# Graph layer in turns of 1,920 edges: register loads, the copy of the sums, the carry and the statistics are placed anew

**Profiler page.** The page is one execution under the profiler, slowest core; times in us unless marked ns, Lnnn a source line. Parts: engine busy times, 40 slices in busy tenths (PEclk is TensorE's granted clock), DMA queues, the critical chain, the costliest instruction groups (busy, mean ns, idle before and its releaser), DMA issues.

```text
span 1243.2 us, 20726 instructions
## 1 busy us (share of the span) xinstructions
PE 971.9 (78%) x6178; PEld 749.8 (60%) x6178; DVE 1091.8 (88%) x1488; ACT 630.8 (51%) x1405; POOL 875.1 (70%) x851
## 2 busy tenths in 40 slices
PE   0006788888888888888888888888888888888894
PEld 0005565766666665767666766657666677667572
DVE  7937799999999999999999999999999989999972
ACT  4502455454545555555545455555545465555543
POOL 6467777777777777777777777777777777777300
PEclk9998899899999999899999899999999989999996
DMA  8351445454444444444544444444544444444300
GB/s 250 152 161 52 136 126 143 120 156 123 141 130 132 136 125 138 122 141 124 151 127 133 125 135 136 124 138 125 154 117 145 134 127 136 125 136 124 100 21 7
DMA packets 173442, 159.53 MB, mean 128 GB/s; under 512 B 19811, under 2 KB 151411, under 8 KB 173411
## 3 DMA queue, kind: packets, MB, share of 16 engines
q1 hardware_dynamic: 146819, 104.66, 28.7%
q0 software_dynamic: 26592, 54.51, 15.7%
HBM read 148.81 MB, written 10.29 MB: 128 GB/s over the span
## 4 chain that ended last, share of the span: by engine, by line
DVE 59%; issue 15%; PE 13%; DVEq 5%; ACT 4%; POOL 3%; DMA 2%; ACTq 0%; SPq 0%; POOLq 0%
DVE zM L751 16%; DVE MM L759 16%; DVE S L780 9%; PE MT L952 5%; POOL S L491 3%; DVE oT L802 3%; PE MT L950 3%; DVE S L775 2%; PE DN L959 2%; PE DN L961 2%; DVEq L852 2%; DVEq L785 2%; DVE st L814 1%; DVE OH L742 1%; ACT MM L511 1%
## 5 line engine op out<-in xcount | busy, mean ns | idle before, releaser
L491 POOL DMA_INDIRECT S<-hn_rows,gidx x831 | 842.6, 1014 | 269.6 <-issue 252.3
L959 PE MATMUL DN<-OH,ex 128*128 128x128 f32 x1662 | 329.2, 280 | 13.7 <-DVE S L780 13.6
L961 PE MATMUL DN<-OH,S 128*128 128x128 f32 x1662 | 325.2, 278 | 0.0
L959 PEld LDWEIGHTS DN<-OH,ex 128*128 128x128 f32 x1662 | 256.8, 195 | 22.4 <-DVE S L780 22.4
L961 PEld LDWEIGHTS DN<-OH,S 128*128 128x128 f32 x1662 | 256.2, 195 | 0.0
L751 DVE TENSOR_TENSOR_SCAN zM<-cap,MM,zM 128x1920 f32<-128x1920 bf16 (+1 forms) x56 | 234.0, 4179 | 9.9 <-PE zM L939 6.1
L952 PE MATMUL MT<-MM,negI 128*128 128x512 f32 (+1 forms) x444 | 232.2, 606 | 0.0
L759 DVE TENSOR_TENSOR_SCAN MM<-cap,zM 128x1920 f32<-128x1920 bf16 (+1 forms) x56 | 230.2, 4110 | 0.0
L565 ACT ACTIVATE ex<-MT 128x512 f32<-128x512 f32 x222 | 120.0, 567 | 141.1 <-PE MT L952 141.1
L950 PEld LDWEIGHTS MT<-ident,MM 128*128 128x128 f32 x831 | 105.6, 149 | 132.9 <-issue 107.8
L939 PE MATMUL zM<-ident,MM 128*128 128x128 f32 x831 | 120.4, 290 | 61.3 <-ACT MM L554 60.6
(11 more groups left out here) (106 smaller groups left out, 869.9 us busy)
## 6 DMA issues: line engine op xcount, KB each, us to landing
S<-in_edge_attr SPq DMA_DIRECT2D x55, 960.0 KB
cap<-cap_row SPq DMA_DIRECT2D x56, 480.2 KB, 3.9
S<-hn_rows,gidx POOLq DMA_INDIRECT x831
xw<-xh_rows SPq DMA_DIRECT2D x56, 64.0 KB, 1.8
hw<-hn_rows SPq DMA_DIRECT2D x56, 64.0 KB
out_rows<-res SPq DMA_DIRECT2D x56, 64.0 KB
S<-in_x SPq DMA_DIRECT2D x4, 768.0 KB, 7.3
xh_rows<-S SPq DMA_DIRECT2D x4, 768.0 KB, 3.9
```

What stands on the lines that cost most here:

```text
L491: gp.indirect_dma_start(S[:, c.row, j, :], None, hn_dram[:, :], bass.IndirectOffsetOnAxis(ap=gidx[:, c.slot, j:j + 1], axis=0)).then_inc(s ...
L959: pe.matmul(DN[:, 0:P], ex[:, c.par, j, :], OH[:, c.par, j, :], start=(j == 0), stop=(j == c.tiles - 1), skip_group_check=True)
L961: ins = pe.matmul(DN[:, P:2 * P], S[:, c.msg, j, :], OH[:, c.par, j, :], start=False, stop=(j == c.tiles - 1), skip_group_check=True)
```

**Starting point.**

| what | value |
|---|---|
| median of 3 runs | 1245.34 us (1243.49 to 1245.37) |
| profiled execution, its own time | 1245.0 us |
| span of the profile | 1243.2 us |
| VectorE (DVE) busy | 1091.8 us, 88% |
| TensorE (PE) busy | 971.9 us, 78% |
| GpSimd (POOL) busy | 875.1 us, 70% |
| ScalarE (ACT) busy | 630.8 us, 51% |
| chain that ended last | DVE 59%, issue 15%, PE 13% |
| two forward scans in a row start at | 603.16 and 622.91 us |
| most gathers on GpSimd | 0.94 us, 0.30 us idle between two |

**Reference program.**

```python
h  = max(layernorm(x), 0)
hn = relu((h - bn_mean) * rsqrt(bn_var + 1e-5) * bn_weight + bn_bias)
msg     = relu(hn[src] + edge_attr) + 1e-7
logits  = msg * t
seg_max = segment_max(logits, dst)
ex      = exp(logits - seg_max[dst])
denom   = segment_sum(ex, dst)
agg     = segment_sum(msg * ex / (denom[dst] + 1e-16), dst)
y = (agg + hn) @ W1 + b1
y = relu(layernorm(y) * ln_weight + ln_bias)
return x + (h + y @ W2 + b2)
```

**Change tried.** The table index `nb` and the window base of a turn are loaded into VectorE's registers right behind the issue of the forward scan, in place of just ahead of their use. The copy of columns 1 to 127 of the sums from `DN` to the tables moves to ScalarE (`merge_copy`), which loads `nb` for itself; VectorE merges column 0 once that copy is done. The carry's minimum and subtraction become one instruction. The statistics of the hidden layer stand between the first and the second half of the weighting. On TensorE the transposition of the window's rows moves one group of gaps earlier, behind the second of four.

```diff
--- before.py
+++ after.py
@@ -93,7 +93,7 @@
         unsorted = later[0:RB, :].rearrange("r (b p) -> r b p", b=NB)
         far = OH[:, 0, :, :].rearrange("p j c -> p (j c)")[:, 0:K * T + K]
         capw = cap[0:RB, CAPS - 1, 0:NB * P].rearrange("r (b p) -> r b p", b=NB)
-        carry = sb("carry", [P, SLOTS, 2])
+        carry = sb("carry", [P, SLOTS])
         fac = sb("fac", [P, SLOTS])
 
         tab = sb("tab", [P, 2, NW])
@@ -180,7 +180,6 @@
         s_oh = sem("onehot_ready")
         s_fwd = sem("forward_max_done")
         s_scan = sem("scans_done")
-        s_cm = sem("carry_min_done")
         s_gap = sem("carry_gap_ready")
         s_mT = sem("logit_gap_ready")
         s_z = sem("logits_ready")
@@ -189,6 +188,7 @@
         s_p = sem("weighted_msg_ready")
         s_sum = sem("sums_ready")
         s_mrg = sem("chunk_merged")
+        s_mcp = sem("sums_copied")
         s_tab0 = sem("tables_cleared")
         s_xw = [sem(f"x_window_loaded{q}") for q in range(XW)]
         s_hw = [sem(f"hn_window_loaded{q}") for q in range(2)]
@@ -556,7 +556,7 @@
 
             def carry_factor(c):
                 act.wait_ge(s_gap, c.k + 1)
-                act.activation(fac[:, c.slot:c.slot + 1], carry[:, c.slot, 1:2], ACT.Exp).then_inc(s_fac, 1)
+                act.activation(fac[:, c.slot:c.slot + 1], carry[:, c.slot:c.slot + 1], ACT.Exp).then_inc(s_fac, 1)
 
             def exponentials(c, groups):
                 for g in groups:
@@ -564,6 +564,12 @@
                     act.wait_ge(s_mT, c.k * GROUPS + g + 1)
                     act.activation(ex[:, c.par, a:b, :].rearrange(tiles_flat), MT[g % 2][:, 0:(b - a) * P], ACT.Exp,
                                    scale=-1.0).then_inc(s_exp, 1)
+
+            def merge_copy(c):
+                act.wait_ge(s_sum, c.k + 1)
+                wait_count(act, s_agg, c.k)
+                nb = act.value_load(of(nbi, c.k), min_val=0, max_val=N)
+                act.activation(tab[:, :, bass.ds(nb + 1, P - 1)], dn[:, :, 1:P], ACT.Copy).then_inc(s_mcp, 1)
 
             NEWTON = 9
 
@@ -607,6 +613,8 @@
                 m, w, n = c.back(1), c.back(2), c.back(-1)
                 if w.exists():
                     hidden_activate(w.k)
+                if m.exists():
+                    merge_copy(m)
                 if c.exists():
                     carry_factor(c)
                     exponentials(c, range(0, min(2, c.groups)))
@@ -626,6 +634,8 @@
             relu(Chunk(0, 0))
             logits(Chunk(0, 0), 0)
             logits(Chunk(0, 0), 1)
+            act.wait_ge(s_nb, 1)
+            act.wait_ge(s_tab0, 1)
             turns(act, turn, LOOPS - 1)
 
             def general_scalar():
@@ -750,7 +760,6 @@
                 n = c.edges
                 v.tensor_tensor_scan(zM[:, 0:n], caps[:, 0:n], zM[:, 0:n],
                                      before, ALU.min, ALU.max).then_inc(s_fwd, 1)
-                v.tensor_tensor(carry[:, c.slot, 0:1], before, caps[:, 0:1], ALU.min).then_inc(s_cm, 1)
 
             def backward_scan(c):
                 caps = cap[:, c.u % CAPS, :]
@@ -761,8 +770,9 @@
 
             def carry_gap(c):
                 v.wait_ge(s_scan, c.k + 1)
-                v.wait_ge(s_cm, c.k + 1)
-                v.tensor_tensor(carry[:, c.slot, 1:2], carry[:, c.slot, 0:1], Mb[:, c.par, 0:1], ALU.subtract).then_inc(s_gap, 1)
+                before = Mb[:, 1 - c.par, CE - 1:CE]
+                v.scalar_tensor_tensor(carry[:, c.slot:c.slot + 1], cap[:, c.u % CAPS, 0:1], before, Mb[:, c.par, 0:1],
+                                       ALU.min, ALU.subtract).then_inc(s_gap, 1)
 
             def add_rows(c):
                 v.wait_ge(s_g[c.slot], 16 * (T * c.rounds(SLOTS) - (T - c.tiles)))
@@ -774,19 +784,17 @@
                 for a, b in c.halves:
                     v.tensor_tensor(S[:, c.msg, a:b, :], S[:, c.msg, a:b, :], S[:, c.row, a:b, :], ALU.add).then_inc(s_add, 1)
 
-            def weight(c):
-                for n, (a, b) in enumerate(c.halves):
+            def weight(c, n):
+                for a, b in c.halves[n:n + 1]:
                     v.wait_ge(s_exp, c.k * GROUPS + -(-b // 4))
                     v.tensor_tensor(S[:, c.msg, a:b, :], S[:, c.msg, a:b, :], ex[:, c.par, a:b, :], ALU.mult).then_inc(s_p, 1)
 
-            def merge(c):
-                v.wait_ge(s_sum, c.k + 1)
+            def merge(c, nb):
+                v.wait_ge(s_mcp, c.k + 1)
                 v.wait_ge(s_fac, c.k + 1)
-                nb = v.value_load(of(nbi, c.k), min_val=0, max_val=N)
                 wait_count(v, s_mrg, c.k)
                 v.scalar_tensor_tensor(tab[:, :, bass.ds(nb, 1)], tab[:, :, bass.ds(nb, 1)], fac[:, c.slot:c.slot + 1],
-                                       dn[:, :, 0:1], ALU.mult, ALU.add)
-                v.tensor_copy(tab[:, :, bass.ds(nb + 1, P - 1)], dn[:, :, 1:P]).then_inc(s_mrg, 1)
+                                       dn[:, :, 0:1], ALU.mult, ALU.add).then_inc(s_mrg, 1)
 
             def wait_own(s, n):
 
@@ -839,24 +847,31 @@
                 m, w, n = c.back(1), c.back(2), c.back(-1)
                 if c.exists():
                     forward_scan(c)
+                if m.exists():
+                    nb = v.value_load(of(nbi, m.k), min_val=0, max_val=N)
+                    base = v.value_load(of(nbc, m.k), min_val=0, max_val=N - P)
+                if c.exists():
                     backward_scan(c)
                     carry_gap(c)
                 if n.exists():
                     add_rows(n)
                 if m.exists():
-                    merge(m)
+                    merge(m, nb)
                 if w.exists():
                     finish(w.k, w.par, w.u % XW)
                 if m.exists():
                     wait_own(s_mrg, m.k + 1)
-                    aggregate(m.k, v.value_load(of(nbc, m.k), min_val=0, max_val=N - P))
+                    aggregate(m.k, base)
                     mlp_input(m.k)
                 if n.exists():
                     onehot(n)
                 if c.exists():
-                    weight(c)
+                    weight(c, 0)
                 if m.exists():
                     hidden_stats(m.k, m.par)
+                if c.exists():
+                    weight(c, 1)
+                if m.exists():
                     hidden_moments(m.k)
                     hidden_guess(m.k)
             add_rows(Chunk(0, 0))
@@ -987,11 +1002,11 @@
             def turn(c):
                 m, n = c.back(1), c.back(-1)
                 if c.exists():
-                    gap(c, range(0, c.groups - 1))
+                    gap(c, range(0, max(1, c.groups - 2)))
                 if m.exists():
                     hn_transpose(m.k, m.u % XW, m.rounds(XW), m.par, m.rounds(2))
                 if c.exists():
-                    gap(c, range(c.groups - 1, c.groups))
+                    gap(c, range(max(1, c.groups - 2), c.groups))
                 if m.exists():
                     hidden(m.k)
                 if n.exists():
```

**After the run.** Run time went down by 1.4%.

| what | before | after |
|---|---|---|
| median on the chip | 1244.41 us (1242.79 to 1245.37, 4 runs) | 1226.47 us (1224.25 to 1229.50, 4 runs) |
| ratio to before, 95% interval | | 0.9859 (0.9834 to 0.9884) |
| span of the profile | 1243.2 us | 1224.7 us |

The account below looks back on a forecast made before the run. VectorE was taken to bound the kernel; its turn would fall from 19.75 to 18.35 us, but TensorE's loop allows about 18.9, so 0.75 to 0.85 us over some 53 turns, about 40 us: 1206 us, range 1188 to 1228.

Parts of the forecast that it names:

- What VectorE saves: VectorE's loop turn: four pieces come off, together about 1.4 us, leaving about 18.35 us of 19.75 us.
- the carry minimum: VectorE, ahead of the backward scan: the minimum goes, so the scan starts 0.13 us earlier each turn.
- the copy: Copy of the sums, moved from VectorE into ScalarE's idle time; VectorE's next instruction stood 0.33 us behind it.
- the 0.74 us ahead of the aggregate: VectorE idle, read as a register load behind the merge wait; under the forward scan about 0.68 us comes back.
- the 0.27 us ahead of the moments: VectorE idle between statistics and moments, 0.27 us a turn, to be filled by the second weighting.
- The loop of TensorE and ScalarE: Sums to transposes: 9.10 plus 9.63 us make 18.73 us, about 18.9 with hand-overs, limiting the gain per turn.
- The gathers: GpSimd: 15 per turn, about 18.6 us; one held up to 1.85 us should shrink, a few microseconds kept otherwise.
- The forecast way to a slower kernel: Statistics wait for ScalarE's hidden-layer copy, delaying the sums: 0.42 us over 56 turns, about 1269 us; chance of slower 0.05.

**Why the prediction was wrong in size.**

The direction was right and the measured time lay within the range, but the forecast gain of 39 us was more than twice the 18 us that came. That the range held the time is luck in part, as two errors worked against each other. With two of 15 gathers left out of both kernels the change was worth 70.4 us, so by that measure a supposed limit of TensorE and ScalarE took some 31 us too much off, and the gathers took some 52 us, where the prediction kept a few.

**Main cause.** The changed kernel is held by GpSimd's gathers: 831 of them one behind the other, whose last one ended at 1161.9 us, against 1164.6 us before. With 13 gathers per chunk in place of 15 (the rows of two tiles left out of the computation) the changed kernel took 1168.33 us in place of 1226.47, while the kernel before, with the same 13, went only from 1243.04 to 1238.68. The 18 us are what VectorE could gain until it met the stream: 14.2 us of head start used up, 2.6 us from the stream itself, 1.7 us behind the last addition.

**What VectorE saves: right.** The prediction took the carry minimum, the copy, the 0.74 us ahead of the aggregate and the 0.27 us ahead of the moments off the turn and came to 18.35 us from 19.75. An undisturbed turn takes 18.43 us. That the 0.74 us was a register load behind a wait is borne out: at the call of the aggregate the trace of the kernel before shows a load of 0.31 us and register operations of 0.19 us in VectorE's queue, and with the load issued under the forward scan the idle ahead of the aggregate is gone (2.2 us in the whole run, against 40.9). The copy moved away in the same change, and no run moves the loads alone.

**The loop of TensorE and ScalarE: estimated too long.** This loop runs from the sums through the gap work, the exponentials and the logits to the transposes and back to the sums. The prediction put it at 18.73 us, 18.9 with hand-overs, and let it cut the gain to 0.8 us a turn. In an undisturbed turn of the changed kernel the gap work starts at 603.06 and again at 621.49, that is 18.43 us apart. The two spans that were added overlap: in the kernel before, the sums started at 602.43, ahead of the transposes' end in the trace at 602.60, so the 0.17 us counted twice and the added 0.17 us of hand-overs were not there. In the changed kernel the span from the gap work to the transposes' end also came out 0.07 us shorter (603.06 to 612.62), and the next gap work started 0.07 us ahead of the end that the trace gives for the work before it. This cap did not exist at 18.9 us. With 13 gathers per chunk in both kernels the change brought 70.4 us, about 1.25 us for each of 56 turns (the mean turn fell from 20.0 to 18.8 us); that is close to VectorE's sum of 1.4 us a turn, which the prediction had worked out and then set aside. In that changed kernel TensorE and ScalarE lead the chain that ended last, with 46% and 23%, so their loop is the next limit, at less than 18.9 us.

**The gathers: the step that failed.** The prediction saw that GpSimd issues without a pause, took 18.6 us for 15 gathers, read the one gather of 1.85 us as held up by the addition, expected that hold-up to shrink in a shorter turn, and kept only "a few microseconds" for the case that it did not. Its own numbers already gave more: with one gather of 1.85 us and the 0.30 us behind it, 15 gathers come to 19.5 us, longer than the 18.9 us of the forecast turn. In the kernel before, 108 gathers lasted over 0.97 us, about two a turn and not one. The hold-up did not shrink: the gathers' time beyond their usual 0.944 us was 58 us in the whole run before and 55 us after. From the first gather at 69.0 us to the end, 15 gathers take 19.7 us (1092.9 us for 831), not 18.6, against 18.43 us of an undisturbed turn. So the lead had to run out, and then VectorE waits. This could be read off the trace before: 842.6 and 252.3 us in 831 gathers is 1.318 us each, or 19.8 us per 15, the length of the turn that was to be shortened. That VectorE did not wait showed only that the two were nearly equal and that the gathers had a lead.

**What stretches a gather: shown.** Of the 148 gathers that last over 0.97 us in the changed kernel, 147 start between the start and the end of a row in which VectorE adds rows or weights messages, instructions with two inputs in SBUF (144, if a row's first 0.1 us is not counted); of the 672 gathers that start at another time, one lasts that long, the first of all. One of the 147, in the timelines of GpSimd and VectorE in the changed kernel:

```profile
583.55 0.94 POOL L491 DMA_INDIRECT S<-hn_rows,gidx  x1 [0.30 <-issue]
584.79 1.83 POOL L491 DMA_INDIRECT S<-hn_rows,gidx  x1 [0.30 <-DVE S L785]
586.93 0.94 POOL L491 DMA_INDIRECT S<-hn_rows,gidx  x1 [0.30 <-issue]
```
```profile
583.57 2.23 DVE L785 TENSOR_TENSOR S<-S 128x1024 f32<-128x1024 f32 x2
```

The gather of 584.79 starts in the second addition and ends at 586.62, which is the additions' end at 585.80 and most of a gather's usual 0.94 us: it stood until VectorE was done. The one ahead, which starts 0.02 us before the additions, is not stretched. With the second operands of additions and weightings taken from PSUM (other numbers than the kernel needs), and nothing else changed in the order or the waits, the mean gather fell from 1011 to 946 ns and the kernel to 1175.08 us; the kernel before with the same operands stayed at 1243.74 us. The page SBUF — State Buffer of the Trainium skill, section "Who interferes with whom", states that a VectorE instruction with two SBUF inputs contends with a GpSimd instruction that reads SBUF, as its second input comes through a read interface that both share; the traces agree with that here, and a gather does read its indices from SBUF. Which access of the gather is held up no run here shows.

**The forecast way to a slower kernel** (the statistics, now ahead of the second weighting, wait for ScalarE's copy and hold up the sums) exists but is small: 21.4 us of such waits in the whole changed kernel, part of it in turns that were late through the gathers already, and 13.5 us in the run with 13 gathers, which still took 1168.33 us.

**What to carry to other kernels.**

An engine that works without a pause beside the busiest one is the next limit, even where nobody waits for it yet: compare its time per turn, stretched as it is in the trace, with the shortened turn, and read its lead as the whole gain that is to be had before it binds. When two instructions of different engines stretch one another, look at the operands first: here the change was worth nearly 70 us with a second input in PSUM, and as much with fewer gathers, where by itself it brought 18. Both runs left part of the computation out; a kernel that does this with the right values was not built. Adjacent spans read from a timeline overlap at the hand-over, so measure a loop from one start to the same start a turn later where the trace has it.

**What was not expected of the hardware.**

When VectorE catches up with the gathers, it waits 3 to 4 us at a time, not a few tenths: from the third chunk on, the changed kernel has 13 waits of 3.06 to 4.04 us and two of 0.30 us. At 624.57 the addition began 4.2 us behind the end of the chunk's last gather instruction (620.33), while in the turn before 1.9 us had been enough (599.99 + 0.94 to 602.82). The chunks' last gathers, in GpSimd's timeline of the changed kernel:

```profile
599.99 0.94 POOL L491 DMA_INDIRECT S<-hn_rows,gidx  x1 [0.30 <-issue]
...
619.39 0.94 POOL L491 DMA_INDIRECT S<-hn_rows,gidx  x1 [0.30 <-issue]
```

SyncE's timeline has a load of 960 KB of edge attributes issued behind the first of them and just ahead of the end of the second:

```profile
601.17 0.39 SPq L364 DMA_DIRECT2D S<-in_edge_attr  x1
...
619.57 0.38 SPq L364 DMA_DIRECT2D S<-in_edge_attr  x1
```

The same order stands in all 13 chunks with a long wait: there such a load was issued 0.5 to 1.1 us before the chunk's last gather ended, and in no other chunk was one issued so close ahead of that end. That the rows land late because they share the DMA engines with that load is argued from this order; no run moves the load. Such a wait is followed by some four turns that mostly run at 18.3 to 19.7 us, until the lead is used up again; so the mean turn came to 19.8 us, about the pace of the gathers.
